# A quantised feed-forward computed inside the turns of attention instead of in a block ahead of it

### Which function is being tuned?

```python
def fp4_quant_dequant(x):                 # blocks of 16 along the last dim
    xb = x.reshape(shape[:-1] + (shape[-1] // BLOCK, BLOCK))
    scale = jnp.max(jnp.abs(xb), axis=-1, keepdims=True) / 6.0
    scale = jnp.maximum(scale, jnp.float32(1e-12))
    xn = xb / scale
    idx = jnp.searchsorted(_MID, jnp.abs(xn))
    q = _GRID[idx] * jnp.sign(xn) * scale
    return q.reshape(shape)

gate = fp4_linear(x, w_gate)              # both operands go through fp4_quant_dequant
y = fp4_linear(x, w_up)                   # 128 -> 352
h = jax.nn.silu(gate) * y
return fp4_linear(h, w_down)              # 352 -> 128

xn = _layernorm(x, axis=-1)
x = x + _L0_attn_ref(xn, ...) + _L0_ffn_ref(xn, ...)   # 16 heads of 64, causal, with a ghost term
```

### What does the change do?

The first block keeps the statistics, the normalisation, the split into halves, the quantisation of the weights and the addition of the output bias to the residual. The feed-forward moves into `attention`: one tile of 128 tokens per turn, one stage in front of the turn that finishes it. It takes four more fills per turn of the two work slots (`ffn_x`, `ffn_up`, `ffn_h`, `ffn_down`). Each tile of the input is loaded again and normalised again by ScalarE. SiLU becomes a clamp on VectorE, three steps on ScalarE (exp, ln, exp, from the table set of attention) and two products on GpSimd. For room in memory the ring of probability buffers has 7 places instead of 8, and the inverted denominators one buffer instead of two, with a wait for their reader.

```diff
-def quantized_feed_forward(nc, k, raw, sources):
...
+def first_norm(nc, k, raw, sources):
...
+            invert_root(0)
+            attention_constants(pool, nc, raw, const_made)
+            for b in range(1, BATCH):
+                invert_root(b)
+            make_sink(pool, k)
+            pool.wait_ge(raw.loaded, 96)
+            for c in range(CHUNKS):
+                pool.wait_ge(normed.sem, c + 1)
+                out = k.resid[:, c * TC:(c + 1) * TC, :]
+                pool.tensor_tensor(out, out, bias_b[:].unsqueeze(1).broadcast_to([P, TC, D]), ALU.add)\
+                    .then_inc(biased.sem, 1)
...
+            pe.wait_ge(wlinks.sem, FP4_LINKS + 2)
+            for j in range(6):
+                pe.transpose(bank[GATE + j // 3][:, j % 3 * P:(j % 3 + 1) * P], wq_rows[:, j, :], k.ident[:])\
+                  .then_inc(wturned.sem, 1)
+            pe.wait_ge(wlinks.sem, 2 * FP4_LINKS + 2)
+            for j, (at, w) in enumerate(IC):
+                pe.transpose(bank[DOWN][0:w, j * P:(j + 1) * P], wdq_rows[:, at:at + w], k.ident[:])\
+                  .then_inc(wturned.sem, 1)
...
+            act.preload_act_table_set("natural_log_exp_and_others")
+            for c in range(CHUNKS):
+                normalise(c)
+                if c:
+                    keep_hi(c - 1)
+            keep_hi(CHUNKS - 1)
+            act.wait_ge(raw.attn_loaded, ATTN_LOADS)
+            act.activation(raw.w_hi[:], w_raw[:], ACT.Copy).then_inc(w_split.sem, 1)
...
+            for b in range(BATCH):
+                statistics(b)
+                if b:
+                    low_half(2 * b - 2)
+                    low_half(2 * b - 1)
             dve.wait_ge(raw.loaded, 96)
             quantize_weights(w_rows[:].rearrange("p t d -> p (t d)"), wq_rows[:].rearrange("p t d -> p (t d)"),
                              6 * D // QB)
...
+            low_half(CHUNKS - 2)
+            low_half(CHUNKS - 1)
+            quantize_weights(wd_rows[:], wdq_rows[:], INNER // QB)
+            dve.wait_ge(w_split.sem, 1)
+            dve.tensor_tensor(raw.w_lo[:], w_raw[:], raw.w_hi[:].bitcast(F32), ALU.subtract)
...
-RING = TB
+RING = TB - 1
...
-        [("rows", n, 0), ("rows", n, 1)] * lives(n) + [("neg", t, 1)] * lives(t) + [("den", t - 1, 1)] * lives(t - 1),
-        [("rows", n, 2), ("rows", n, 3)] * lives(n) + [("out", t - 1, 1)] * second(t - 1),
+        [("rows", n, 0), ("rows", n, 1)] * lives(n) + [("neg", t, 1)] * lives(t) + [("den", t - 1, 1)] * lives(t - 1)
+        + [("ffn_x", n)] * lives(n),
+        [("rows", n, 2), ("rows", n, 3)] * lives(n) + [("ffn_up", n)] * lives(n)
+        + [("out", t - 1, 1)] * second(t - 1),
         [("rows", n, 4), ("rows", n, 5)] * lives(n) + [("den", t, 0)] * lives(t)
         + [("v", n, 0)] * (lives(n) and n % 2 == 0),
         [("rows", n, 6), ("rows", n, 7)] * lives(n) + [("neg", n, 0)] * lives(n)
-        + [("v", n, 1)] * (lives(n) and n % 2 == 0),
-        [("rows", n, 8), ("rows", n, 9)] * lives(n) + [("out", t, 0)] * second(t),
+        + [("ffn_h", t)] * lives(t) + [("v", n, 1)] * (lives(n) and n % 2 == 0),
+        [("rows", n, 8), ("rows", n, 9)] * lives(n) + [("ffn_down", t)] * lives(t) + [("out", t, 0)] * second(t),
...
-        rden = sbuf(ctx, nc, "rden", [P, 2, CH])
+        rden = sbuf(ctx, nc, "rden", [P, CH])
...
+            def load_tile(m):
+                hold(sp, x_normed, m - 1)
+                sp.dma_start(fin[:, m % 2, :], x[m * P:(m + 1) * P, :]).then_inc(x_in[m % 2].sem, 16)
...
+            def ffn_turn_x(m):
+                slots.wait_free(pe, "ffn_x", m)
+                pe.wait_ge(x_pool.sem, x_pool.at(m, 4))
+                pe.transpose(work[:, slots.at("ffn_x", m), 0, 0:P], fx_t[1][:], k.ident[:]).then_inc(x_turned.sem, 1)
+            def ffn_up(m):
+                slots.wait_free(pe, "ffn_up", m)
+                slots.wait_done(pe, "ffn_x", m)
+                for i in range(2):
+                    ins = pe.matmul(work[:, slots.at("ffn_up", m), i, 0:INNER], fxT[:],
+                                    raw.wguT[:, i * INNER:(i + 1) * INNER], start=True, stop=True)
+                ins.then_inc(gated.sem, 1)
+            def ffn_turn_h(m):
+                slots.wait_free(pe, "ffn_h", m)
+                pe.wait_ge(hq_done.sem, m + 1)
+                for j, (at, w) in enumerate(IC):
+                    ins = pe.transpose(work[0:w, slots.at("ffn_h", m), 0, j * P:(j + 1) * P], fh_t[1][:, at:at + w],
+                                       k.ident[:])
+                ins.then_inc(h_turned.sem, 1)
+            def ffn_down(m):
+                slots.wait_free(pe, "ffn_down", m)
+                slots.wait_done(pe, "ffn_h", m)
+                for j, (at, w) in enumerate(IC):
+                    ins = pe.matmul(work[:, slots.at("ffn_down", m), 0, 0:P], fhT[0:w, j, :], raw.wdT[0:w, j, :],
+                                    start=(j == 0), stop=(j == 2))
+                ins.then_inc(downed.sem, 1)
...
+                    if step == 1 and then:
+                        ffn_turn_x(n)
+                    if step == 2 and then:
+                        ffn_up(n)
+                    if step == 4 and now:
+                        ffn_turn_h(t)
+                    if step == 5 and now:
+                        ffn_down(t)
...
                 act.wait_ge(den_made.sem, den_made.at(t, g + 1))
-                slots.release(act.activation(rden[:, g, :], work[:, slots.at("den", t, g), 0, :], ACT.Ln,
+                if 2 * t + g:
+                    act.wait_ge(av_done.sem, 2 * t + g)
...
+            def ffn_normalise(m):
+                act.wait_ge(x_in[m % 2].sem, 16 * (m // 2 + 1))
+                if m:
+                    act.wait_ge(x_pool.sem, x_pool.at(m - 1, 1))
+                act.activation(fx[:], fin[:, m % 2, :], ACT.Identity, bias=raw.shift[:, m:m + 1],
+                               scale=k.rstd[:, m:m + 1]).then_inc(x_normed.sem, 1)
...
+            def ffn_keep_up(m):
+                act.wait_ge(gated.sem, m + 1)
+                hold(act, h_div, m)
+                slots.release(act.activation(gu[:], work[:, slots.at("ffn_up", m), :, 0:INNER], ACT.Copy),
+                              "ffn_up", m)
+            def ffn_sigmoid(m):
+                act.wait_ge(clamped.sem, m + 1)
+                act.activation(sig[:], sig[:], ACT.Exp, scale=-1.0).then_inc(sig_made.sem, 1)
+                act.wait_ge(sig_made.sem, sig_made.at(m, 1))
+                act.activation(sig[:], sig[:], ACT.Ln, bias=raw.ones[:, 0:1]).then_inc(sig_made.sem, 1)
+                act.wait_ge(sig_made.sem, sig_made.at(m, 2))
+                act.activation(sig[:], sig[:], ACT.Exp, scale=-1.0).then_inc(sig_made.sem, 1)
+            def ffn_keep_h(m):
+                act.wait_ge(h_turned.sem, m + 1)
+                hold(act, downed, m)
+                act.activation(fhT[:, 0:2, :].rearrange("p a d -> p (a d)"),
+                               work[:, slots.at("ffn_h", m), 0, 0:2 * P], ACT.Copy)
+                slots.release(act.activation(fhT[0:96, 2, :], work[0:96, slots.at("ffn_h", m), 0, 2 * P:3 * P],
+                                             ACT.Copy), "ffn_h", m)
             act.preload_act_table_set("natural_log_exp_and_others")
+            ffn_normalise(0)
...
+                if then:
+                    ffn_keep_x(n)
+                if lives(t + 2):
+                    ffn_normalise(t + 2)
...
+                    if step == 2 and then:
+                        ffn_keep_up(n)
...
+                    if step == 4 and now:
+                        ffn_keep_h(t)
+                    if step == 4 and then:
+                        ffn_sigmoid(n)
...
+            def block_scales(chain, src, top, scale, rinv, ready):
+                chain.link(dve.tensor_reduce(top[:], blocks(src), AX.X, ALU.max, apply_absolute_value=True))
+                ready()
+                chain.link(dve.tensor_scalar(scale[:], top[:], 1.0 / 6.0, 1e-12, ALU.mult, ALU.max))
+                chain.link(dve.reciprocal(rinv[:], scale[:]))
+                dve.tensor_scalar(rinv[:], rinv[:], BELOW, None, ALU.mult).then_inc(chain.count.sem, 1)
...
+            def ffn_scale_h(m):
+                dve.wait_ge(h_made.sem, h_made.at(m, 2))
+                block_scales(Chain(dve, h_scaled, m), fh, fh_max, fh_scale, fh_rinv,
+                             lambda: hold(dve, hq_done, m))
+            def ffn_binades_h(m):
+                dve.wait_ge(h_div.sem, m + 1)
+                hold(dve, h_turned, m)
+                binades(Chain(dve, h_links, m), fh_t[0][:], fh_t[1][:]).then_inc(h_links.sem, 1)
+            def ffn_round_h(m):
+                chain = Chain(dve, h_links, m)
+                chain.n = 2
+                dve.wait_ge(h_links.sem, h_links.at(m, 2))
+                chain.link(dve.tensor_tensor(fh_t[0][:], fh_t[0][:], fh_t[1][:], ALU.add))
+                dve.tensor_tensor(fh_t[0][:], fh_t[0][:], fh_t[1][:], ALU.subtract).then_inc(h_links.sem, 1)
```

(174 more changed lines are left out.)

197 lines of the change are left out of this document (27 added, 170 removed).

### Where does the old version spend its time?

How to read it: one execution, slowest core, us unless ns; L and a number is a source line. 1 busy time by engine, 2 the same in 40 slices (tenths; PEclk the granted TensorE clock), 3 DMA queues, 4 the chain that set the end, 5 groups by cost and what they waited for, 6 DMA issues and landing times. The chain is left out here.

```text
span 2427.1 us, 41340 instructions
## 1 busy us (share of the span) xinstructions
PE 2180.1 (90%) x13914; PEld 1453.8 (60%) x13914; DVE 1637.9 (67%) x3995; ACT 1421.7 (59%) x2483; POOL 1532.4 (63%) x1548
## 2 busy tenths in 40 slices
PE   3666999999999999999999758999999999996994
PEld 1445666666666666666666435666666566664883
DVE  5776555555555555555555346888888888884996
ACT  2222444444444444454444457888888888896883
POOL 5663556556656556655655635888788788884563
PEclk8778999999999999999999978999999999998997
DMA  2002000000000000000000010000000000000555
GB/s 88 0 1 101 3 1 1 1 1 1 1 1 1 1 1 1 1 1 1 1 1 1 14 40 6 20 12 16 14 16 16 12 20 16 6 8 19 152 165 148
DMA packets 54461, 55.63 MB, mean 23 GB/s; under 512 B 9440, under 2 KB 39584, under 8 KB 54112
## 3 DMA queue, kind: packets, MB, share of 16 engines
q1 hardware_dynamic: 48192, 40.44, 5.5%
q0 software_dynamic: 4992, 10.30, 1.3%
q10 hardware_dynamic: 1056, 2.10, 0.3%
HBM read 34.22 MB, written 18.60 MB: 22 GB/s over the span
## 5 line engine op out<-in xcount | busy, mean ns | idle before, releaser
L862 ACT ACTIVATE probT<-score_t 128x512 f32<-128x512 f32 (+3 forms) x768 | 335.0, 488 | 583.2 <-PE score_t L749 578.9
L1015 POOL TENSOR_TENSOR prob_sum<-prob_sum,probT 128x1024 f32<-128x1024 f32 (+3 forms) x256 | 414.4, 1619 | 50.1 <-ACT probT L862 27.0
L911 DVE TENSOR_REDUCE neg_part<-work 128x2 f32<-128x1024 f32 (+3 forms) x256 | 250.6, 1021 | 194.9 <-PE work L729 192.8
L761 PE MATMUL av<-probT,v_sb 128*64 128x512 f32 (+3 forms) x1536 | 286.9, 494 | 0.0
L1007 POOL TENSOR_SCALAR_AFFINE_SELECT probT<-probT 128x256 f32<-128x256 f32 x256 | 118.8, 464 | 262.5 <-ACT probT L862 261.8
L1022 POOL TENSOR_TENSOR prob_sum<-probT 128x768 f32<-128x768 f32 x64 | 135.0, 2110 | 175.2 <-ACT probT L862 175.2
L1589 PE MATMUL l_bank<-l_h,l_w 128*128 128x512 f32 x512 | 230.4, 593 | 1.0 <-ACT l_x L1693 1.0
L1721 DVE TENSOR_SCALAR l_xhat<-l_bank,l_mv,l_rstd 128x128 f32<-128x128 f32 x512 | 173.1, 401 | 50.1 <-POOL l_rstd L1481 42.8
L911 DVE TENSOR_REDUCE neg_max<-work 128x2 f32<-128x256 f32 (+3 forms) x128 | 103.3, 826 | 137.0 <-PE work L729 136.9
L1638 ACT ACTIVATE l_h<-l_bank,l_col 128x512 f32<-128x512 f32 x256 | 175.2, 686 | 26.2 <-PE l_bank L1556 25.1
L761 PEld LDWEIGHTS av<-probT,v_sb 128*64 128x64 f32 x1536 | 98.7, 136 | 147.6 <-issue 95.8
(11 more groups left out here) (295 smaller groups left out, 5825.7 us busy)
## 6 DMA issues: line engine op xcount, KB each, us to landing
e_w_raw<-in_e_w SPq DMA_DIRECT2D x46, 256.0 KB
sorted_rows<-sink SPq DMA_DIRECT2D x1, 6072.0 KB, 18.3
e_rows<-sorted_rows SPq DMA_DIRECT2D x23, 264.0 KB, 3.3
l_w<-in_l_w SPq DMA_DIRECT2D x16, 256.0 KB, 2.7
resid<-in_x SPq DMA_DIRECT2D x4, 512.0 KB, 7.3
out<-resid SPq DMA_DIRECT2D x8, 256.0 KB, 2.6
w_raw<-in_wqkv SPq DMA_DIRECT2D x1, 1536.0 KB, 8.1
l_wqkv<-in_l_wqkv SPq DMA_DIRECT2D x8, 192.0 KB, 2.5
```

The lines of the kernel that those rows point to most:

```text
L761: ins = pe.matmul(av[half(h), c0:CH], v_sb[:, t // 2 % 2, j, t % 2 * P + h * DH:t % 2 * P + h * DH + DH], probT[:, n % RING, h, c0:CH], st ...
L862: act.activation(probT[:, n % RING, h, c0:CH], st[:, (2 * n + h) % 3, c0:CH], ACT.Exp, scale=SCALE)\
L911: slots.release(dve.tensor_reduce(to.rearrange("p h a -> p (h a)"), work[:, slots.at("rows", n, r), :, 0:width], AX.X, ALU.max, negate=Tru ...
L1015: pool.tensor_tensor(to, to, slot, ALU.add).then_inc(summed.sem, 1)
```

### How long did it take before?

| | before |
|---|---|
| median of 3 runs | 2428.97 us (2428.37 to 2430.55) |
| the profiled execution | 2428.8 us, its span 2427.1 us, mean granted clock 0.957 |
| TensorE matmul busy (PE) | 2180.1 us, 90% of the span |
| VectorE (DVE) | 1637.9 us, 67% |
| ScalarE (ACT) | 1421.7 us, 59% |
| GpSimd (POOL) | 1532.4 us, 63% |

### Faster or slower?

About level: a run takes 0.38% more time than it did.

| | before | after |
|---|---|---|
| median | 2429.28 us (9 runs) | 2439.44 us (9 runs, 2434.30 to 2445.17) |
| ratio to before | | 1.0038, 95% interval 1.0026 to 1.0050 |
| span of the profiled execution | 2427.1 us | 2440.3 us |

The account below looks back on a forecast made before the run. It took TensorE to bound attention and hand-overs the block ahead of it: 2429 - 160 (first block) + 86 (TensorE's instructions) + 20 (waiting) = 2375 us, 8 times in 10 between 2345 and 2408 us.

Parts of the forecast that it names:

- What the block saves: First block ahead of attention: from some 222 us to an estimated 62 us, so 160 us leave the path.
- the old block was bound by hand-overs: Block ahead of attention: from 180 to 240 us TensorE has 38 of 60 us at a clock of 0.80.
- TensorE's instructions: Each attention turn: gate and up 1.27 us, down 0.77 us, four transposes 0.66 us; 2.7 us, or 86 us in 32 turns.
- The waits: Attention's two work slots, four more fills, ring one place shorter: 0.6 us of waiting per turn, 20 us in all.
- VectorE's load: Attention turns of about 34 us: VectorE gains an estimated 3.5 to 5 us per turn, which its idle time holds.
- the strongest slower way: Attention: feed-forward steps precede row maxima and mask clearing, TensorE waits at four new hand-overs; turn grows 5.5 us, 2445 us.

### Why was the prediction wrong?

The prediction was 2375 us, faster; the kernel took 2439.44 us, against 2429.28 us before.

**The main cause.** The feed-forward left a block in which TensorE was busy 38 of 60 us and went onto the one engine that attention already filled to 99%; and the place of its down product in TensorE's order made that engine wait about 2.1 us in every second turn, ten times with a fall of its clock. The short first block saved 165.0 us and the turns grew by 170.8 us. That growth comes in three parts, each the difference of two kernels:

- 107 us is TensorE's own part. With the feed-forward left out, attention took 1120.0 us, as before (1120.1 us); with only TensorE's instructions, the four fills, ScalarE's steps and the last addition in it, 1226.9 us. About 99 us of this is busy time and 7 us idle time.
- 16 us is the work of VectorE and GpSimd, with the down product placed behind the value products (1242.6 us). That work, 220 us more of VectorE alone (623.32 against 843.61 us), is largely hidden.
- 48 us is the place of the down product ahead of the value products (1290.9 us). Half of it, 24 us, is idle time: in 15 of 31 turns TensorE waits about 2.1 us for row maxima that are late. The other half is work done at the lower clock: the stretch has 51 us at 1.2 GHz, and none when the wait is hidden. The place costs this only together with VectorE's and GpSimd's steps: without them the same place had 3.6 us of waits.

The first two parts alone leave a gain: with the down product moved, the kernel took 2393.16 us, 1.5% less than before. The third turned that into a loss.

**What the block saves: right.** It forecast a first block of 62 us and 160 us saved; attention now opens at 61.07 us instead of 226.04 us. The sum had no term for the lead-in of attention, which grew by 7.5 us; 3.5 us of that remain with the feed-forward left out. That the old block was bound by hand-overs agrees with what the work costs in the turns, 99 us of TensorE for a block part of 165 us, but no run tried it.

**TensorE's instructions: right kind, too small.** It took 2.7 us per turn, 86 us, from the durations of the same matmuls elsewhere. With VectorE's and GpSimd's steps left out they cost 107 us between the denominators, 3.4 us per turn. The term was priced by means within one run of equal matmuls; in one turn of attention gate and up take 1.38 us from start to next start instead of 1.27 us, down 0.87 instead of 0.77, the transposes 0.73 instead of 0.66, with 0.27 us of idle time. That makes 3.25 us. Another 3.6 us in all, 0.1 us per turn, are the short waits ahead of the down product in other turns; the rest is not assigned.

**The waits: the step that failed.** It allowed 0.6 us of waiting per turn, 20 us in all, because "The slots' order leaves a score unit between most hand-overs". Measured were 64 us beyond TensorE's own part: 16 us that the turn as a whole did not hide, and 48 us at one place. The score unit ahead of the down product is the narrowest of the turn, 128 columns and about 0.6 us, while the slot that the product needs comes free after maxima over 1024 columns, about 1.2 us each on VectorE. In front of those stood four small steps that together took 2.47 us in a turn with the long wait (569.40 to 571.87 us), 1.63 us of it in one of them. TensorE waited 35.6 us there, 15 times about 2.1 us and 16 times 0.22 us. An allowance spread over the turn hid the one hand-over with no slack; the question to ask was which fill has its reader's work just ahead of it. With the down product behind two value products, and nothing else changed, the kernel took 2393.16 us, inside the forecast range of 2345 to 2408 us. VectorE's load was forecast too low as well: 3.5 to 5 us per turn against 7.4 us measured (614.35 to 843.70 us).

**The clock: missing.** The sum had no term for it. The clock was 1.00 through all of attention before. After, in the 4 us from 402 to 406 us TensorE was busy for 1.85 us, and from 406 to 410 us the clock stood at 0.50. By the split above, 24 us idle and 24 us of slower work, this doubled the price of the wait. The Trainium skill, page "TensorE: Matmul & The Clock Gate", section "What's actually happening", says that the clock has a slow and a fast state, 1.2 and 2.4 GHz, set by how busy TensorE has lately been. The trace agrees: only 1.00 and 0.50 occur in its records, and each of the ten falls in attention lies within 0.7 us of the end of a wait of about 2.1 us; five such waits saw no fall.

**The price of the strongest slower way was right, its mechanism only in part.** It gave 5.5 us more per turn and 2445 us, with 2.7 us for instructions and the rest for waits at each of the four new hand-overs. The turn did grow by 5.5 us, but 3.4 us of that is TensorE's own part, about 0.8 us is the lower clock, which the way did not name, and of the 57 us of TensorE's waits on other engines 35.6 us stand at one hand-over, the down product. That the total agrees is partly luck.

**Why a step of 8 columns takes 1.6 to 2 us.** VectorE's small scaling step lasted 1.63 us, and its end lay within 0.04 us of that of GpSimd's sum, which had begun 0.22 us before it. With that group of steps moved one step of the turn earlier, one of them took 2.06 us on average, the wait left the down product (3.6 us), and it came back at the turned maxima (72.2 us): the kernel took 2480.92 us. The Trainium skill, page "SBUF — State Buffer", section "Who interferes with whom", says that a tensor_scalar of VectorE in its two-port mode and a GpSimd instruction exclude each other, and that the later one waits for the whole of the other. The trace agrees: both instructions end together, VectorE's began second, and the same step took 0.17 us in the turns where GpSimd's sum began only behind it. That the step runs in the two-port mode is not shown by a run.

### What carries over to other kernels?

Before work moves into the shadow of a full engine, subtract what it puts on that engine itself: here 107 of the 165 us saved went there, and moving the down product left TensorE's full busy time as it was (1204.70 against 1204.63 us). Then look for the one hand-over without slack, by the time between the reader's release and the next fill, and not for an average; moving one product behind 1.7 us of other work was worth 46 us. A tiny instruction of VectorE ahead of a release that TensorE waits for can last as long as the rest of the GpSimd instruction beside it (0.17 or 1.63 us for the same step here), and moving it can make the wait larger: here the kernel became 41 us slower.

### What did the runs show that was not expected?

- A wait of about 2 us in every second turn, on an engine that was busy 95% of the time, went with a fall of its clock 10 times out of 15. The time at the lower clock seems to go with the length of single waits more than with their sum: with TensorE's part cut, idle time was 76 us, the longest wait on VectorE 0.8 us, and the low clock 17 us; in the kernel after, 63 us with waits up to 2.2 us, and 51 us; with the small steps earlier, 90 us with waits up to 3.6 us, and 82 us. No run isolated it.
- Which small step of VectorE is held changes from turn to turn. In the kernel after, the second small step for the 8 columns of x (L881) took 2.04 to 2.06 us in one turn and 0.22 to 0.27 us in the next, and the fourth (L883) 0.17 and 1.63 us. For the 22 columns of h the second took 0.18 us in every turn and the fourth mostly 0.43 us, where it ends with a short sum of GpSimd. The moment in GpSimd's order decides, and not the width.
- The times of the kernel after spread over 10.9 us in 9 runs, those of before over 3.8 us. The cause was not tested.
